# Attention and a mixture of experts on one core: a block's transposes placed ahead of the value products of the block before

**Trace summary.** One profiled execution on the slowest core, in us unless ns is written; L12 is line 12 of the kernel. 1 busy time (PEld: TensorE's weight loads), 2 busy tenths in 40 slices (PEclk: granted clock), 3 DMA queues, 4 the chain that ended last, 5 costly groups with the idle time before them and its releaser, 6 DMA issues.

```text
span 705.5 us, 11706 instructions
## 1 busy us (share of the span) xinstructions
PE 635.5 (90%) x3104; PEld 499.8 (71%) x3105; DVE 357.0 (51%) x934; ACT 220.4 (31%) x480; POOL 409.4 (58%) x534
## 2 busy tenths in 40 slices
PE   6799998899989988529999998899999999999993
PEld 3376666666666665417888886788888888888882
DVE  3458636866686687664385433333333333333330
ACT  2133614363445354532332221222222222222220
POOL 3106630866677658875757776656655555555552
PEclk9899999999999998759999999999999999999997
DMA  5238970123211211123474455545444444444432
GB/s 194 64 109 300 339 255 8 53 62 128 82 46 53 97 52 48 53 86 73 98 137 91 102 96 86 86 83 89 76 82 74 80 71 79 76 75 82 74 52 25
DMA packets 53532, 67.31 MB, mean 95 GB/s; under 512 B 8588, under 2 KB 44308, under 8 KB 53368
## 3 DMA queue, kind: packets, MB, share of 16 engines
q0 software_dynamic: 16704, 27.11, 22.2%
q1 hardware_dynamic: 36792, 39.76, 18.1%
HBM read 43.65 MB, written 23.21 MB: 95 GB/s over the span
## 4 chain that ended last, share of the span: by engine, by line
PE 52%; DMA 14%; POOL 11%; DVE 11%; issue 8%; ACT 2%; SPq 2%; POOLq 0%; DVEq 0%; ACTq 0%
PE sc L1525 21%; DMA out_dram<-gb_rows,place_i 7%; PE pmisc L1545 6%; PE po L1545 6%; POOL rows_hbm L517 5%; PE po L1353 4%; PE sc L1338 4%; PE tp L1536 3%; PE tp L1515 2%; DMA rows_hbm<-h_rows,slot_i 1%; DMA work<-in_L_attn_x_dram 1%; PE sc L1417 1%; DVE low L966 1%; DVE stats L868 1%; DVE work L932 1%
## 5 line engine op out<-in xcount | busy, mean ns | idle before, releaser
L1525 PE MATMUL sc<-high,hinT 128*128 x568 | 197.4, 409 | 10.6 <-DVE low L966 10.6
L611 POOL DMA_INDIRECT out_dram<-gb_rows,place_i x71 | 113.1, 1593 | 88.1 <-DVE gb_rows L1198 51.5
L1525 PEld LDWEIGHTS sc<-high,hinT 128*128 128x128 f32 x568 | 108.3, 191 | 32.8 <-issue 11.0
L1190 DVE TENSOR_TENSOR fused<-act_sb,sc 128x512 f32<-128x512 f32 x71 | 48.8, 687 | 128.6 <-PE sc L1525 128.6
L817 ACT COPY fusedT<-tp 128x512 f32<-128x512 f32 x71 | 41.6, 586 | 226.9 <-PE tp L1536 226.9
L1525 PE MATMUL sc<-low,hinT 128*128 x284 | 111.9, 394 | 0.0
L599 POOL DMA_INDIRECT gb_rows<-gb_hbm,place_i x71 | 71.3, 1004 | 58.5 <-POOL place_i L594 56.9
L517 POOL DMA_INDIRECT rows_hbm<-h_rows,slot_i x64 | 63.2, 987 | 19.7 <-issue 15.2
L1353 PE MATMUL po<-work 128*128 128x256 f32 x288 | 68.2, 382 | 6.7 <-DVE h L955 6.3
L1338 PE MATMUL sc<-work 128*128 128x512 f32 (+3 forms) x192 | 69.3, 498 | 1.5 <-DVE work L989 1.5
L1545 PE MATMUL po<-down_sb,fusedT 128*128 x288 | 68.1, 379 | 0.8 <-ACT fusedT L817 0.8
(11 more groups left out here) (222 smaller groups left out, 948.5 us busy)
## 6 DMA issues: line engine op xcount, KB each, us to landing
hin<-rows_hbm SPq DMA_DIRECT2D x71, 129.5 KB
work<-in_L_attn_x_dram SPq DMA_DIRECT2D x4, 1024.0 KB, 8.5
xr<-in_L_attn_x_dram SPq DMA_DIRECT2D x32, 128.0 KB, 2.3
out_dram<-h SPq DMA_DIRECT2D x32, 128.0 KB, 1.7
raw<-n_kernel_gating_EDF_dram SPq DMA_DIRECT2D x8, 512.0 KB, 5.2
raw<-L_ffn_kernel_up_EDF_dram SPq DMA_DIRECT2D x8, 512.0 KB, 6.2
down_sb<-ffn_kernel_down_EFD_dram SPq DMA_DIRECT2D x8, 512.0 KB, 7.2
work<-in_L_wmod_dram SPq DMA_DIRECT2D x1, 1536.0 KB, 10.2
```

The source lines that it names most:

```text
L611: pool.indirect_dma_start(out=out_rows, out_offset=bass.IndirectOffsetOnAxis(ap=place_i[:, n, 0:1], axis=0), in_=gb_rows[:, n, :], in_offs ...
L1190: dve.tensor_tensor(fused[:, :], act_sb[:, :], sc[1][:, 0:F], ALU.mult).then_inc(fused_made, 1)
L1525: mm = pe.matmul(sc[w][:, 0:F], hinT[:, par, x_low, c * P:(c + 1) * P], rhs, start=(c == 0 and not x_low and not w_low), stop=(c == DC - 1 ...
```

**Timings so far.**

- median of three runs: 701.56 us (698.57 to 702.42)
- profiled execution, its own time: 707.31 us
- its span in the trace: 705.5 us
- PE busy: 635.5 us (90%)
- DVE busy: 357.0 us (51%)
- ACT busy: 220.4 us (31%)
- GpSimd (POOL) busy: 409.4 us (58%)
- mean granted clock of PE: 0.961 of full

**Computes.**

```python
B, S, D = 4, 1024, 256                 # batches, tokens, width
h = layernorm(x) * (1 + ca) + sa       # sa, ca, ga, sb, cb, gb from silu(c) @ wmod, per batch
q, k, v = split(h @ W)
scores = triu(q @ k.T)                 # d_k = 1; upper triangle kept
scores = where(scores == 0, -9e15, scores)
x = x + ga * (softmax(scores) @ v)
h = layernorm(x) * (1 + cb) + sb
x = x + gb * moe(h)                    # 8 experts, top 2 of a softmax router, gate/up/down of 256x512
```

**Change tried.** In step k PE now does the transposes of block k directly behind the scores of block k+1; the value products of block k-1 and, from step 5 on, a logits product come behind these transposes and ahead of pm. ACT's copy of the logits moves behind its copies of the transposes, in the same way. Everything else keeps its place: pm, its copy, and the exponentials behind that copy.

```diff
@@ ScalarE @@
                 for k in range(NT):
-                    if k >= NT - OWN_LG:
-                        logits_out(b, k - (NT - OWN_LG))
                     for g, n in groups_of(k):
                         u = TPU.buf(b, ("p", k, g))
                         act.wait_ge(tp_full[u], TPU.full(b, ("p", k, g)))
                         act.copy(probT[:, k % 2, g * P:(g + n) * P], tp[u][:, 0:n * P]).then_inc(tp_free[u], 1)
+                    if k >= NT - OWN_LG:
+                        logits_out(b, k - (NT - OWN_LG))
@@ TensorE @@
                         scores(b, k + 1)
-                    if k >= 1:
-                        values(b, k - 1)
-                    if k >= NT - OWN_LG:
-                        logits(b, b, k - (NT - OWN_LG))
                     pe.wait_ge(exp_made, nth(b, NT, k))
                     for g, n in groups_of(k):
...
                         mm.then_inc(tp_full[TPU.buf(b, u)], 1)
+                    if k >= 1:
+                        values(b, k - 1)
+                    if k >= NT - OWN_LG:
+                        logits(b, b, k - (NT - OWN_LG))
                     if k == 0 and not first:
                         logits(b, b, 7)
```

**After the run.** Slower: a run takes 0.57% more time than it did.

The changed kernel takes 705.03 us (median of 20 runs, 701.94 to 708.35), the kernel before 701.44 us in 20 runs beside it. The ratio is 1.0057 with a 95% interval of 1.0041 to 1.0073: slower by 0.57%, 4.0 us of 701.44.

The account below looks back on a forecast made before the run. PE, nearly always busy, was taken to set the end of the attention stage. About 2.0 us lost per batch, 8 us in four, less 2 and 2 us, gave net about 4 us: 705.6 us, range 700 to 710.

Parts of the forecast that it names:

- The net, 4 us slower on 701.56, to 705.6: Whole kernel: 8 us of new PE delays in four batches, less 2 us and 2 us set against them.
- The transposes moved forward do not make the exponentials earlier: Attention: exponentials of block k+1 stay behind ACT's copy of pm, and pm behind the value products; only cover is lost.
- About 0.6 us in step 2 and 0.8 us in step 7 of each batch: PE idles about 0.6 us before step 2's transposes; step 7's value products wait behind the exponentials, about 0.8 us.
- In the other steps the scores are long enough to cover: Attention steps other than 2, 7 and the logits' steps 5 to 7: scores cover the exponentials, so no delay.
- Pm waits about 0.3 us for the logits' copy in steps 5 to 7: Pm directly follows the logits and waits for their copy, 0.17 us plus hand-over, until now hidden under the transposes.
- Waits that vanish or absorb the delays, 4 us: Router's transposes find their buffers free (2 us), and waits for DVE absorb some delays (2 us).
- The strongest way to the other side, 697 us, by earlier work for ACT and DVE: Waits of 6.3 and 2.3 us vanish, new waits fall into idle time; faster by over 0.5% got 0.15.

**Why the prediction was right, and where its terms were off.**

The main cause of the 4.0 us is that the change takes two waits of PE (TensorE) out of cover and brings the exponentials no earlier in exchange. ACT (ScalarE) starts the exponentials of a block only behind its copy of pm, the small transpose that carries the weight of the masked keys, and PE reaches pm only behind the value products, so the moved transposes ask for exponentials that are no earlier than before; and pm, which used to have the transposes between itself and the logits, now follows the logits directly and waits for their copy out of the shared PSUM buffer. Each was taken up by itself. With the exponentials taken ahead of pm's copy in two of eight steps, 4.0 us of the transposes' waits went and the changed kernel fell from 1.0057 to 1.0008 of the kernel before, 3.4 us (about ±1.8). With the logits placed between transposes and value products, pm's 4.2 us of waits went and it fell to 1.0017, 2.8 us (about ±1.6). The same early exponentials in the kernel before, where the value products cover them, changed nothing (0.9996).

- *The net, 4 us slower on 701.56, to 705.6.* It held: 705.03 us, slower by 4.0 us by the ratio. The sum behind it has a slip: its own terms, 0.6, 0.8 and three times 0.3 us, make 2.3 us in a batch and 9.2 in four, not 2.0 and 8, so the net would have been about 5 us. That is inside the range too.
- *The transposes moved forward do not make the exponentials earlier.* Right, and it is the step that decides. In step 2 of the second batch DVE's (VectorE's) mask was ready at 119.14 us and the exponentials began at 120.36 us, behind pm's copy. The Trainium skill (PSUM — Partial Sum Buffer, Engine vs sequencer instructions) says that ScalarE's queue is strictly first in, first out; the trace agrees, with 3.25 us in which ACT stood at that copy while the exponentials behind it could have begun for the last 1.06 us (119.14 to the copy's start at 120.20).
- *About 0.6 us in step 2 and 0.8 us in step 7 of each batch.* Step 7 is 0.76 us in all four batches. Step 2 is 0.47 us in the first two and 1.41 and 1.25 us in the others. There the mask is in time (in the third batch at 184.48 us, the exponentials at 186.64 us), but ACT stood 5.6 and 5.4 us at a copy of finished rows that waited for GpSimd; the exponentials taken ahead of pm's copy alone, which leaves that copy ahead of them, removed only the former. The sum of what pm's place in ACT's queue causes is 2 x 0.47 + 4 x 0.76 = 4.0 us of waits, and 3.4 us of time by the run; 5.6 us (4 x 1.4) had been set for it.
- *In the other steps the scores are long enough to cover.* This step failed. Three batches show waits of 1.26, 0.54 and 2.23 us in step 4, and the first one of 2.17 us in step 5, 6.2 us. There DVE's mask itself is late: the trace shows ACT idle until the mask is ready, so pm's place in ACT's queue cannot be the cause. With the two of step 2 behind the copy of finished rows they are 8.9 us. All six stayed, 10.6 us in all, when the exponentials of steps 2 and 7 went ahead of pm's copy.
- *Pm waits about 0.3 us for the logits' copy in steps 5 to 7.* Right: 0.35 us, twelve times, 4.2 us, of which 2.8 us came back when value products were put in between.
- *Waits that vanish or absorb the delays, 4 us.* Too small in the waits. The 6.3 us that value products waited for DVE and the 2.9 us of the router's transposes went altogether. But the 6.3 us were not won. The value products had waited in the same six steps in which the transposes wait now: 0.87, 0.94, 1.14 and 2.10 us at the four late masks and 0.66 and 0.56 us in the two of step 2, now 2.17, 1.26, 0.54, 2.23, 1.41 and 1.25 us. Whichever stands first shows the wait, and the 6.3 us went to the transposes as 8.9 us. The two terms that the prediction got wrong, these six waits (hardly provided for, 8.9 us) and vanished waits (set at 4 us, 9.6 us in all), nearly cancel. Even so, the rows that the change touched wait 7.4 us more, not 4, while the time rose by 4.0 us. That the sum came out is in part luck; it was better than its parts.
- *The strongest way to the other side, 697 us, by earlier work for ACT and DVE.* It did not happen, since ACT's queue held the exponentials back. With the exponentials or the logits put right by themselves, the time came near that of the kernel before (1.0008 and 1.0017); no run was clearly under it.

What stays open is the exact split. The two prices, 3.4 and 2.8 us, have uncertainties of nearly 2 us each, and their sum is more than the 4.0 us lost. Part of the difference may be what the change wins, such as the 2.9 us of the router's transposes; no run shows that gain by itself. Putting the logits back ahead of the transposes did not add to the early exponentials (1.0024 with both), and in its trace the logits wait up to 2.6 us for their own input. Early exponentials together with the logits between transposes and value products, which would remove both waits at once, were not run.

**What to carry to other kernels.**

Before moving a consumer forward on one engine, follow its producer back through the queue of the other engine: if the producer stands there behind something that depends on the work that was overtaken, it comes no earlier, and the move only strips a wait of its cover. Look also at what the moved work used to separate, since two users of one buffer that become neighbours on an engine wait for the copy between them. A wait that vanishes from one line of a profile is a gain only if its releaser was not simply late, for then the next line shows it.

**What the runs showed that was not expected.**

A wait that is removed can come back on another line. With the exponentials taken ahead of pm's copy, 4.0 us of waits went, the six that were left grew from 8.9 to 10.6 us, and the time fell by 3.4 us. With the logits placed between transposes and value products, 4.2 us went, 1.0 and 1.3 us were seen on other lines, and the time fell by 2.8 us. Neither gain is measured well enough to say that it is less than the waits removed.

The releaser that a view names is not always the cause: all twelve waits of the transposes are put down to the exponentials, but six come from pm's place in ACT's queue, four from a late mask, and two from a copy that waited for GpSimd.

And a single profiled execution can mislead by about half a per cent: the changed kernel's had a span 2.3 us shorter than the other's while its median was 3.6 us longer, with a granted clock of 0.974 on average against 0.961.
